# Three tiles of table rows per position fetched by SyncE at byte addresses, 125 gathered by GpSimd

## What was changed

SyncE fetches three tiles of a position instead of two, 384 rows in 24 groups of 16 ids, and GpSimd gathers 125 instead of 126. VectorE multiplies the ids of these tiles by 256, the bytes of a row, and SyncE's DMAs take the table as a flat run of bytes that begins at the loaded value. VectorE's clamp now also waits until the previous list of the same parity has been copied.

```diff
-SP_TILES = 2
+SP_TILES = 3
...
+        table_bytes = masked_emb.bitcast(U8).rearrange("v b -> (v b)")
+        ROW = 4 * D
...
+        sp_bytes = sb("sp_bytes", [P, 2, SP_TILES], I32)
...
@@ @block.sync, for each position @@
-                    sp.wait_ge(ids_ready, s + 1)
+                    sp.wait_ge(sp_bytes_ready, s + 1)
                     sp.dma_start(ids_raw[:, par, :], ids[s + LOOKAHEAD]).then_inc(ids_loaded[par], 16)
...
-                        sp.dma_start(sp_ids[:, par, :], ids_ok[:, par, SP_TILE:TILES]
+                        sp.dma_start(sp_ids[:, par, :], sp_bytes[:, par, :]
                                      ).then_inc(sp_ids_ready[par], 16)
...
-                            engines=[mybir.EngineType.SP], min_val=0, max_val=V - 1,
+                            engines=[mybir.EngineType.SP], min_val=0, max_val=(V - 1) * ROW,
...
                             lane, t = divmod(g * SP_GROUP + n, SP_TILES)
-                            sp.dma_start(rows[lane:lane + 1, par, SP_TILE + t, :],
-                                         masked_emb[bass.ds(row_id, 1), :]).then_inc(sp_gathered[par][g], 16)
+                            sp.dma_start(rows[lane:lane + 1, par, SP_TILE + t, :].bitcast(U8),
+                                         table_bytes[bass.ds(row_id, ROW)].rearrange("(a b) -> a b", a=1)
+                                         ).then_inc(sp_gathered[par][g], 16)
...
@@ @block.vector @@
+            def scale(par, count):
+                dve.wait_ge(ids_ready, count)
+                dve.tensor_scalar(sp_bytes[:, par, :], ids_ok[:, par, SP_TILE:TILES], ROW, None, ALU.mult
+                                  ).then_inc(sp_bytes_ready, 1)
...
                 clamp(ids_ok[:, s, :], ids_raw[:, s, :]).then_inc(ids_ready, 1)
+                scale(s, s + 1)
...
                 dve.wait_ge(ids_loaded[par], (i + 2) * 16)
+                dve.wait_ge(sp_ids_ready[par], (i + 1) * 16)
                 dve.wait_ge(z1_stats, s * K1 + K1)
                 clamp(ids_ok[:, par, :], ids_raw[:, par, :]).then_inc(ids_ready, 1)
+                scale(par, s + 3)
```

More of the change, by code:

```diff
@@ L22 @@
 I32 = mybir.dt.int32
+U8 = mybir.dt.uint8
 ALU = mybir.AluOpType
@@ L148, in din_kernel @@
         ids_ready = sem("ids_ready")
+        sp_bytes_ready = sem("sp_bytes_ready")
         rows_free = sem("rows_free")
```

## The program it belongs to

```python
mask = (behaviors > 0).astype(jnp.float32)[..., None]      # behaviors: 16384 x 200 ids
query = emb[x[:, -1]]
ub = emb[behaviors] * mask                                 # 3,276,800 rows
q = jnp.broadcast_to(query[:, None, :], ub.shape)
feat = jnp.concatenate([q, ub, q - ub, q * ub], axis=-1)
h = dice(feat @ au_W1 + au_b1, au_a1)                      # dice: statistics over the users
h = dice(h @ au_W2 + au_b2, au_a2)
score = h @ au_W3 + au_b3
interest = (ub * score * mask).sum(axis=1)
...
out = jax.nn.sigmoid((m @ mlp_W3 + mlp_b3)[:, 0])          # m: two small layers on interest and query
```

## The kernel as it stood

| | before |
|---|---|
| time, median | 31,757.78 us |
| the profiled execution's own time | 31,754.68 us |
| its span in the trace | 31,752.8 us |
| TensorE busy | 15,158.0 us, 48% |
| VectorE busy | 10,835.3 us, 34% |
| ScalarE busy | 6,887.0 us, 22% |
| GpSimd busy | 23,897.9 us, 75% |
| chain that ended last | GpSimd 75%, issue 25% |
| granted TensorE clock, mean | 0.647 |
| DMA | 896.86 MB, 28 GB/s |

### Profiler output for the unedited kernel

The page is one execution under the profiler, slowest core; times in us unless marked ns, Lnnn a source line. Parts: engine busy times, 40 slices in busy tenths (PEclk is TensorE's granted clock), DMA queues, the critical chain, the costliest instruction groups (busy, mean ns, idle before and its releaser), DMA issues.

```text
span 31752.8 us, 315438 instructions
## 1 busy us (share of the span) xinstructions
PE 15158.0 (48%) x37184; PEld 6131.5 (19%) x37184; DVE 10835.3 (34%) x18224; ACT 6887.0 (22%) x9166; POOL 23897.9 (75%) x25332
## 2 busy tenths in 40 slices
PE   4444444444444444444444444444444444444445
PEld 1111112111111111111111111111111111111112
DVE  2333333333333333333333333333333333333333
ACT  1222222222222222222222222222222222222222
POOL 7777777777777777777777777777777777777776
PEclk7666666666666666666666666666666666666666
DMA  2111111111111111111111111111111111111111
GB/s 60 28 28 28 28 28 28 28 28 28 27 28 28 28 28 28 28 28 28 28 28 28 28 28 28 28 28 28 28 28 27 28 28 28 28 28 28 27 28 23
DMA packets 976280, 896.86 MB, mean 28 GB/s; under 512 B 542626, under 2 KB 569122, under 8 KB 974370
## 3 DMA queue, kind: packets, MB, share of 16 engines
q0 software_dynamic: 810496, 831.57, 13.9%
q1 hardware_dynamic: 163856, 27.27, 0.5%
q10 hardware_dynamic: 418, 25.60, 0.2%
HBM read 882.32 MB, written 25.67 MB: 29 GB/s over the span
## 4 chain that ended last, share of the span: by engine, by line
POOL 75%; issue 25%; PE 0%; POOLq 0%; ACT 0%; DVE 0%; DMA 0%; DVEq 0%; ACTq 0%
POOL rows L284 75%; POOL interest L273 0%; PE score_ps L407 0%; PE stat_ps L400 0%; PE z_ps L392 0%; PE z_ps L394 0%; POOLq L278 0%; PE turned L296 0%; POOLq L282 0%; PE score_ps L379 0%; ACT turned L472 0%; PE z_ps L368 0%; POOLq L280 0%; DMA rows<-masked_emb,ids_ok 0%; PE z_ps L334 0%
## 5 line engine op out<-in xcount | busy, mean ns | idle before, releaser
L284 POOL DMA_INDIRECT rows<-masked_emb,ids_ok x25200 | 23776.8, 944 | 7683.8 <-issue 7683.8
L562 DVE TENSOR_TENSOR prodT<-turned,queryT 128x512 f32<-128x512 f32 x3200 | 2193.6, 691 | 16023.7 <-ACT featT L446 16023.7
L296 PE MATMUL turned<-ident,rows 128*128 128x128 f32 x12800 | 3044.4, 386 | 8985.3 <-DMA rows<-masked_emb,ids_ok 8847.8
L446 ACT ACTIVATE featT<-turned 128x512 f32<-128x512 f32 x3200 | 1900.2, 597 | 21529.5 <-PE turned L296 21528.4
L336 PE MATMUL z_ps<-prodT,wparts 128*64 128x512 f32 x6400 | 4505.7, 827 | 3601.1 <-DVE prodT L562 3601.1
L334 PE MATMUL z_ps<-featT,w_row 128*64 128x512 f32 x6400 | 5093.2, 929 | 56.8 <-ACT featT L446 56.8
L296 PEld LDWEIGHTS turned<-ident,rows 128*128 128x128 f32 x12800 | 2052.0, 196 | 12395.8 <-DMA rows<-masked_emb,ids_ok 10867.0
L624 DVE TENSOR_TENSOR z_ps<-rows,score_ps 128x512 f32<-128x512 f32 x3200 | 2207.2, 695 | 1128.7 <-ACT score_ps L483 1031.7
L336 PEld LDWEIGHTS z_ps<-prodT,wparts 128*64 128x64 f32 x6400 | 1203.6, 196 | 6677.4 <-DVE prodT L562 4025.6
L368 PE MATMUL z_ps<-gate,w 128*64 128x512 f32 x3200 | 1601.9, 980 | 1586.3 <-DVE gate L591 1086.0
L615 DVE TENSOR_TENSOR interest<-interest,z_ps 128x512 f32<-128x512 f32 x3200 | 2164.3, 682 | 0.0
(11 more groups left out here) (57 smaller groups left out, 4434.5 us busy)
## 6 DMA issues: line engine op xcount, KB each, us to landing
rows<-masked_emb SPq DMA_DIRECT2D x51200, 0.2 KB
rows<-masked_emb,ids_ok POOLq DMA_INDIRECT x25200, 2.4
masked_emb<-emb ACTq DMA_DIRECT2D x1, 25000.0 KB
ids_raw<-ids SPq DMA_DIRECT2D x202, 64.0 KB
sp_ids<-ids_ok SPq DMA_DIRECT2D x200, 1.0 KB
interest<-emb,query_ids POOLq DMA_INDIRECT x128
same<-same SPq DMA_DIRECT2D x2, 64.0 KB
b<-au_b SPq DMA_DIRECT2D x8, 0.1 KB
```

Source lines behind the costliest of these rows:

```text
L284: pool.indirect_dma_start(rows[:, par, t, :], None, masked_emb, bass.IndirectOffsetOnAxis(ids_ok[:, par, t:t + 1], 0)).then_inc(gathered[p ...
L296: last = pe.transpose(turned[:, c % 2, r * P:(r + 1) * P], src[:, 2 * r:2 * r + 2, :].rearrange("p t d -> p (t d)"), ident[:, :])
L446: act.activation(featT[:, c % RING, :], turned[:, c % 2, :], ACT.Copy).then_inc(chunk_copied, 1)
L562: dve.tensor_tensor(prodT[:, c % RING, :], turned[:, c % 2, :], queryT[:, c * COLS:(c + 1) * COLS], ALU.mult).then_inc(chunk_times_query, 1)
```

## A guess before measuring

The prediction took GpSimd's gathers to bound the kernel before and SyncE's fetches after: 31,758 + 200 x (165.2 - 157.3) = 33,340 us, 5% slower, between 31,480 and 34,000 us.

## Timing with the edit

Slower: a run takes 2.2% more time than it did.

The changed kernel takes 32,470.26 us (median of two runs, 32,467.77 to 32,472.74) against 31,757.78 us: 712 us or 2.2% slower, ratio 1.0224 with a 95% interval of 1.018 to 1.0268. A later measurement of the same two kernels on one chip gave 1.0228 (1.0211 to 1.0245).

What follows compares the result with a forecast made beforehand.

Steps and rivals of the forecast that it cites:

- GpSimd bounds the kernel before: GpSimd's gathers before the change: 25,200 at 1.248 us each, 31,460 us together, almost the whole span.
- one gather less per position: GpSimd's path: one gather fewer in each of 200 positions removes 250 us, so GpSimd alone ends near 31,508 us.
- Byte addresses remove the fused register instruction and leave the MOVE: SyncE's row fetch: the multiplication goes, the MOVE stays for the table's address, and a fetch falls from 0.416 to 0.338 us.
- The price of the removed instruction: SyncE's row fetch: the fused register instruction costs 37 ns plus a 41 ns gap, 78 ns per fetch.
- SyncE becomes the bound: SyncE's 384 fetches per position: 165.2 us against GpSimd's 156.0 us, so the kernel is 5% slower; chance of slower 0.60.
- the other engines' work stays hidden behind SyncE: Last chunk of a position: arithmetic on the other engines hides behind SyncE's next position; no size given.
- The way to the other side: SyncE's fetch without the MOVE: 0.268 us, 138 us per position, GpSimd still bound, 31,508 us; chance within 2% 0.39.
- If no instruction went: SyncE's fetch stays at 0.416 us, 195 us per position: 39,300 us in all, held less likely, no separate chance.
- 5.9 us between the passes: SyncE between fetch passes: 3.9 us until the list is issued plus an estimated 2 us for it to land.
- the sum that gives 165.2 us per position: SyncE's position after the change: 384 fetches at 0.338 us, 29.5 us of id loads and 5.9 us between passes.
- The forecast rise: Whole kernel: 200 positions, each longer by 165.2 - 157.3 us, added to 31,758 us to give 33,340 us.
- the 0.338 us of a fetch: SyncE's row fetch after the change: 0.416 us less 78 ns for the fused register instruction.

## Review

### Why the prediction missed the size

The main cause of the measured outcome: SyncE became the slower of the two issuers. Its 384 row fetches with 24 loads of ids and the way to the next list take 161.2 us per position (the mean over the 200 positions), where GpSimd's 126 gathers took 157.3 and its 125 would take 156.0. With 16 of the 384 fetches left out, their rows left at zero, and all else as changed, the kernel took 31,529.94 us, 0.8% less than before; with all of them, 2.2% more.

Point by point:

- GpSimd bounds the kernel before, at 1.248 us a gather, and one gather less per position is worth 250 us. Right: with SyncE just under it, 248 us came.
- Byte addresses remove the fused register instruction and leave the MOVE. Right: the instructions of a fetch are now a MOVE of 29 ns and a DMA of 228 ns. The price of the removed instruction was put at 78 ns, its own 37 ns and one of three gaps taken as equal; it is 89 ns, by the 34.3 us per position between three tiles with and without it.
- SyncE becomes the bound, the kernel slower, and the other engines' work stays hidden behind SyncE. Right: the chain that ended last is 80% SyncE and 18% issue. The way to the other side, in which the MOVE went too, did not occur.
- If no instruction went, 39,300 us would follow. Three tiles with row ids as before took 39,281.78 us, but this closeness is in part luck: 189.2 us for fetches and loads were about 2 us too few, and 5.9 us between the passes some 1.7 us too many.
- The failed step is the sum that gives 165.2 us per position. Both its terms were too large: 384 x 0.338 + 29.5 = 159.3 us for the fetches and loads, which take 157.0 us, and 5.9 us from the end of a pass to the next first load (3.9 us until the list is issued and an estimated 2 us for it to land), which are 4.2 us. The position takes 161.2 us: from SyncE's first fetch of the first position to that of the last, (32,183.11 - 106.41) / 199. The forecast rise was 1,582 us, the measured one 712 us.

Where the 870 us between 33,340 and 32,470 us lie:

- Fetches and loads: 2.3 us x 200 = 460 us. The 157.0 us are 155.8 us of pass and 1.23 us for the first load, which lies ahead of it. Two errors partly cancel in the 0.338 us of a fetch. The fetch before was 0.420 us, not 0.416, since a pass of 16 groups shows only 15 loads between its first and last fetch; and the removed instruction was worth 11 ns more than thought. By the trace after, a fetch takes (155.8 - 23 x 1.23) / 384 = 0.332 us.
- Between the passes: 1.7 us x 200 = 340 us. The 3.9 us had been read at one place of the trace before, the end of an iteration, and every position was charged with them. The loop holds two positions, so the branch is passed at every second one. The next pass of the same trace has no branch behind it:

```profile
15175.04 126.04 SPq L260 DMA_DIRECT2D rows<-masked_emb  x256
...
15302.00 0.50 SPq L248 DMA_DIRECT2D sp_ids<-ids_ok  x1
```

  From its end at 15,301.08 to the end of the list's issue at 15,302.50 there are 1.42 us. In the changed kernel this way is 3.82 us with the branch and 1.11 us without, 2.5 us on average, and the list then takes 1.6 us of waiting. The cost of the branch is real: with a prefetch hint for it, 196 us went. The Trainium skill, in "Runtime: NRT & Kernel Launch", section "Instruction fetch mechanics", says that a taken branch to code outside the fetched window makes the sequencer wait for it. The trace is in line with that: 2.43 us without an instruction behind the branch, 0.5 us with the hint.
- The start, 60 us: SyncE begins its first position at 106 us, GpSimd at 166 us, after its 128 gathers of the query rows. A sum of 200 differences to GpSimd's pace leaves this out.

```profile
106.41 153.88 SPq L265 DMA_DIRECT2D rows<-masked_emb  x384
...
L290 POOL DMA_INDIRECT rows<-masked_emb,ids_ok x268: 940/944/953, 166.0 to 499.3; - x134
```

- The remaining 10 us are not split further.

On the load of 16 ids the Trainium skill, in "Runtime: NRT & Kernel Launch", section "Instruction fetch mechanics", gives about 200 ns per register; by that page a load would take an estimated 3.2 us. The trace has 1.23 us for 16 registers, and the measurement decides.

Rivals that fell: that byte addresses or the third tile cost something outside SyncE's instructions. Byte addresses with two tiles took 31,778.16 us beside 31,778.03 us, and the third tile less 16 rows cost nothing beyond GpSimd's own pace. What stays open: copying the list in mid-pass took away 1.55 us of waiting per position but only 1.08 us of time. Some 0.3 us of the difference lie in a longer load behind the copy and a longer gap behind the branch, for which no run shows the reason. Both savings together, the hint and the earlier list, were not tried; 161.1 - 1.1 - 1.0 = 159.0 us is an estimate for them, still above GpSimd's 156.0.

### What to carry to other kernels

When work is moved to an engine with slack, sum its whole period, instructions, loads, loop branch and the way to its next list, and compare it with what is left on the other: here the 5.2 us by which SyncE's 161.2 us exceed GpSimd's 156.0 decided between 0.8% less and 2.2% more. A whole tile was too large a step; a finer split that still fetches every row was not tried. Read the period from two or more turns of the loop, start to start, and not from one gap; where a loop body holds two positions, look at both. Cheaper instructions on an engine that isn't the bound showed no gain at all, yet with three tiles, where SyncE is the bound, they were worth 39,282 - 32,470 = 6,812 us.

### What the runs showed of the hardware

- An instruction on SyncE costs more than its own time: the fused register instruction lasts 37 ns and lengthens each fetch by 89 ns.
- SyncE starts a one-row DMA every 0.32 us when the loaded value is the byte address (a MOVE of 29 ns and the DMA of 228 ns), and every 0.41 us with one fused register instruction more.
- Behind the branch at the end of SyncE's loop 2.4 us passed without an instruction, and 0.5 us with the prefetch hint.
- A load of 16 ids into registers took 1.23 us, 77 ns for each.
- TensorE was busy for 2,602 us less in the slower kernel, with the same number of matmuls, 37,184. The transposes (L296 before, L302 after) fell from 386 to 328 ns each. In the changed kernel most chunks are there when TensorE gets to a position: up to 15,156 us it is busy for 2.8 of 20 us, at a granted clock of 0.50, the lower level of 1.2 GHz, and then for 22.8 of 24 us, at a mean of 0.90, most of it at the upper level of 2.4 GHz. Before, the chunks came at the pace of the gathers: between 15,040 and 15,120 us TensorE was busy for 8.6 to 9.5 of each 20 us, at 0.50 to 0.66. Below, one stretch after and one before (us; busy us and instructions of PE, PEld, DVE, ACT and POOL; granted clock, DMA share, GB/s):

```profile
15156.00:15180.00 24.00, 22.83 (x70) 8.17 (x70) 11.22 (x18) 4.78 (x8) 17.97 (x20) 0.90 0.14 26
```

```profile
15080.00:15100.00 20.00, 8.64 (x16) 2.92 (x16) 2.58 (x4) 1.19 (x2) 15.12 (x17) 0.58 0.14 27
```
